# Decoder layer on one core: 32x32 turns on VectorE in place of turns on TensorE

## The chip, the cores and the metric

The kernel runs on one core of a Trainium2 chip. The metric is the device time of one execution in microseconds. A core has five engines with queues of their own, each working in order: TensorE (PE, with its weight loads as PEld), VectorE (DVE), ScalarE (ACT), GpSimd (POOL), and SyncE (SP), which only issues transfers. The engines wait for each other through semaphores.

## What is computed

One post-norm decoder layer over x of 4 batches x 512 rows x 512 features:

```
x1 = layernorm(x + attention(x))
x2 = layernorm(x1 + cross(x1, context))
y  = layernorm(x2 + ffn(x2))
```

- attention: q, k, v = silu(x W). Linear attention in chunks of 128 rows with a decay per head, 16 heads of 32 features. Its output o is multiplied by a sigmoid gate, then each head is divided by the root of the mean of its 32 squares (the head norm), then multiplied by norm_w and Wo.
- cross: from the context (4 x 512 x 256) a query and a key per context row, softmax over query.key, and x_m = x1 times the transpose of that attention.
- ffn: gate and up projections to 1536 features with weights rounded to 8 bits, silu(gate) * up, and the projection down.

## The kernel before, in words

P = 128, B = 4 batches, C = 4 row tiles, K = G = 4 feature tiles (a group g is 4 heads, J = 4), KC = 2 context tiles, FT = 12 inner tiles. f32 matmuls are made of three products of a high and a low part: ACT copies a PSUM bank to the high part, DVE subtracts it for the low part.

**Order.** Nothing is planned at run time: lists written out by hand give the order of stages, and each engine runs the list and does its own part of each stage. `heads(b, nb)` is the list of the attention phase for batch b, with the projections of the next group or batch mixed in; `outputs_and_values` follows it; both run in a loop over batches 0 to 2. `last_batch()` is the same for batch 3, with the cross stages of batch 0 (marked "X") between its own. Then the feed-forward phase makes one pass per batch: 12 inner tiles and 4 down tiles, with `X_STAGES[f]`, the cross stages of the next batch, after tile f. DVE and POOL run the passes with a `tail` after tile 0: the statistics and the output normalisation of the pass before.

**Head norm, per group.** DVE writes the gated output `og` = (tanh + 1) * o, features on partitions (L1540). ACT squares it into `osq` (L1226). PE multiplies with `head_rows`, a 0/1 matrix, which sums the squares of a head over its 32 partitions and turns the result to rows on partitions (stage "ss", L1389, into bank 4). DVE adds eps (L1546), POOL raises to the power -0.5 (L1142). ACT spreads the 16 factors over 512 columns (stage "wide", L1249), PE turns them back by four 128x128 transposes into bank 5 (stage "heads_back", L1402), DVE multiplies `og` (L1551). ACT and DVE split the product into `ot_hi` (L1256) and `ot_lo` (L1556) for the output matmuls (L1417). ACT's tanh of the next gate (L1242) stands behind `ot_hi` in its queue; PE's turns of k (L1360) need bank 5, so they wait for that tanh.

**Weight preparation.** Nine "prep" stages per batch round the feed-forward weights: two DVE ops (L1493, L1496), two POOL ops (L1119, L1125).

**Cross stages.** "ctx": PE turns the context by 8 transposes (L704) from `cn`, ACT and DVE split it (`ct_hi`, `ct_lo`, L829). "qk": query and key matmuls (L689) with bias. "en" and "soft": scores, minimum (L882), exp (L636), division. "x1t": PE turns an x1 tile by 4 transposes (L704), split into `x1t_hi`, `x1t_lo`. "at": the same for the attention. "xm": x_m matmuls (L689), then x2 and its statistics on DVE. "x2t": turns of x2.

**Inner tiles.** PE makes gate and up (L768), ACT the tanh (L655), DVE `tu` and `fu` (L920, L925) and in pass 0 also scales `wdn` (L929), ACT `fu_hi` (L649), POOL `fu_lo` (L583). A tile needs the `fu` of two tiles before. The output normalisation of the last row tile (L934) waits for POOL's rstd (L555), which POOL makes in its `tail`, behind `fu_lo` of tile 0.

**Transfers.** SP issues all that matter: `load_ctx` (L520, 512 KB in one load) after PE has turned the context before, `load_x1` (L525), the stores of x1 (L1025) and of the output (L516). For the second batch `load_ctx(1)` is issued after the stores of x1.

Of the kernel before, what the change touches and what calls it, by code (L numbers as in the profile page):

```python
# [38 lines left out]
I32 = mybir.dt.int32  # L39
# [25 lines left out]
XP_USES = 24  # L65
# [9 lines left out]
def build(nc, x, ctx_in, ld, wq, wk, wv, wo, wg1, wg2, nw, xwq, xbq, xwk, xbk,  # L75
# [4 lines left out]
    ctx_t = ctx_in.rearrange("b (t p) d -> b p t d", p=P)  # L80
    gate_t = gate_w.rearrange("(k p) f -> k p f", p=P)
# [3 lines left out]
    with ExitStack() as top:  # L85
# [21 lines left out]
        with ExitStack() as ph:  # L107
# [27 lines left out]
            head_rows = s1("head_rows", [P, J])  # L135
# [5 lines left out]
            og = s1("og", [P, 2, N])  # L141
            osq = s1("osq", [P, C, P])
            rs_wide = osq
# [4 lines left out]
            xy = s1("xy", [P, C, D])  # L148
            ss_e = s1("ss_e", [P, G, C * J])
# [17 lines left out]
            diff_i = osq[:, 0, :].bitcast(I32)  # L167
            diff = osq[:, 1, :]
# [14 lines left out]
            ident_zero, head_rows_step, wg1_zero = sem("ident_zero"), sem("head_rows_step"), sem("wg1_zero")  # L183
# [12 lines left out]
            state_step, sq_ready, ss_ps, ss_done = sem("state_step"), sem("sq_ready"), sem("ss_ps"), sem("ss_done")  # L196
            rs_ready, rs_wide_done, bc_ps, bc_done = sem("rs_ready"), sem("rs_wide_done"), sem("bc_ps"), sem("bc_done")
# [46 lines left out]
            def heads(b, nb):  # L244

                st = []
                for g in range(G):
# [12 lines left out]
                    if g >= 1:  # L260
                        st.append(("wide", b, g - 1))
# [3 lines left out]
                    if g >= 1:  # L265
                        st.append(("heads_back", b, g - 1))
# [8 lines left out]
                    st += [("gated", b, g), ("k_turned",) + later, ("prep", b, (1, 3, 4, 6)[g])]  # L275
                return st

            def outputs_and_values(b, nb):

                g = G - 1  # L280
                return [("v", nb, 0), ("ss", b, g), ("g1", nb), ("wide", b, g), ("v", nb, 1), ("prep", b, 7),
                        ("v", nb, 2), ("heads_back", b, g), ("ot", b, g), ("v", nb, 3), ("out", b, 0), ("stats", b, 0), ("prep", b, 8),
                        ("out", b, 1), ("stats", b, 1), ("norm", b, 0), ("out", b, 2), ("stats", b, 2), ("norm", b, 1),
                        ("out", b, 3), ("stats", b, 3), ("norm", b, 2), ("norm", b, 3)]
# [9 lines left out]
            def last_batch():  # L294
# [7 lines left out]
                    ("X", "qk"), ("ss", b, g - 1), ("scores", b, g), ("probs", b, g), ("state", b, g), ("prep", b, 5),  # L302
                    ("wide", b, g - 1), ("X", "en", 0, 1), ("heads_back", b, g - 1), ("values", b, g, 0),
                    ("values", b, g, 1), ("X", "soft", 0, 1), ("ot", b, g - 1), ("values", b, g, 2), ("gate", b, g),
                    ("values", b, g, 3), ("prep", b, 6), ("gated", b, g),
                    ("X", "x1t", 0, 1), ("ss", b, g), ("X", "en", 2, 3), ("X", "soft", 2, 3), ("wide", b, g),
                    ("prep", b, 7), ("X", "x1t", 2, 3), ("heads_back", b, g), ("ot", b, g), ("X", "at", 0, 1),
# [25 lines left out]
            def run_loads(sp, stage, first_loads, later_loads, loop):  # L333
# [15 lines left out]
        with ExitStack() as ph:  # L349
# [5 lines left out]
            cn = s2("cn", [P, C, CTX])  # L355
            xw_hi = s2("xw_hi", [P, 2, KC, P], F32R)
# [26 lines left out]
            down_b = s2("down_b", [P, D])  # L383

# [7 lines left out]
            sc_step, sqrt_done, scales_done, wdn_done = sem("sc_step"), sem("sqrt_done"), sem("scales_done"), sem("wdn_done")  # L392
            xp_ps, xp_done, xhi_done, exp_done = sem("xp_ps"), sem("xp_done"), sem("xhi_done"), sem("exp_done")
# [27 lines left out]
            def x1t_use(t):  # L421
# [4 lines left out]
                     + [AT + m for m in range(C)] + [X2T + t for t in range(C)])  # L426

# [4 lines left out]

            def xp(b, n):
                if first_x(b):
                    return bank[n % 2 if n < EN0 else n % 4]
                return bank[6 + n % 2]

            def xp_result(b, n):
                return XP_USES * b + n + 1

            def xp_free(b, n):
                return XP_USES * b + n + 1

            def xp_read(b, n):
                return 2 + XP_USES * b + n + 1

            def xhi(b, n):
                return len(HIGHS) * b + HIGHS.index(n) + 1
# [47 lines left out]
            def sync_phase2(sp):  # L496
# [29 lines left out]

                def loop():

                    load_ctx(1)
# [6 lines left out]
                    load_x1(1)  # L536
                    for i in range(B):
                        if i + 2 < B:
                            load_ctx(i + 2)
                            load_x1(i + 2)  # L540
# [5 lines left out]
                return first_loads, later_loads, loop  # L546
# [54 lines left out]
            def scalar_phase2(act):  # L601
# [7 lines left out]
                def x_stage(b, st):  # L609
# [7 lines left out]
                    elif st[0] == "squares":  # L617
                        act.wait_ge(og_done, 1 + B * G)
                        act.wait_ge(prep_done, 1 + B * PREP)
                        for n in range(*share(SQ_ACT, SQ, st[1])):  # L620
                            dst, w = sq_piece(n)
                            nc.scalar.activation(dst, w, ACT.Square).then_inc(sq_act, 1)
                    elif st[0] == "ctx":
# [44 lines left out]
            def tensor_phase2(pe):  # L668
# [38 lines left out]
                def x_stage(b, st):  # L707
# [9 lines left out]
                    elif st[0] == "norms":  # L717
                        column_norms()
                    elif st[0] == "ctx":
# [880 lines left out]
```

## Time and profile before

| what | value |
|---|---|
| median of 3 runs | 679.79 us (677.73 to 680.32) |
| the profiled execution's own time | 677.62 us |
| its span, first to last instruction | 675.9 us |
| mean granted PE clock | 0.995 of full speed |
| busy share of the span | PE 96%, PEld 62%, DVE 56%, POOL 47%, ACT 33% |
| chain that ended last | PE 89%, DVE 4%, ACT 2%, issue 2% |

The three runs differ by 0.4%. The profiled execution is the one that all rows come from; its span leaves out 1.7 us around the instructions. A high busy share over the whole span is a mean over stages, so it has to be read again by stage. In the attention phase a batch takes 73.8 us, in the feed-forward phase a pass takes 86 us; between 290 and 354 us both phases overlap.

### The profile page before, as it was taken

The numbers are of one execution on the slowest core, as the hardware profiler recorded it, in microseconds if no ns is written. First come the engines' busy times: TensorE is split into PE (matmuls) and PEld (weight loads), VectorE is DVE, ScalarE is ACT, GpSimd is POOL, SyncE is SP. The second block draws the span as 40 slices with busy tenths as digits, with TensorE's granted clock in tenths as the row PEclk, the third lists the DMA queues.
The fourth block names the chain that finished last, engine by engine and source line by source line (L and its number), as shares of the span: only waits on it lengthen the run. The fifth ranks groups of instructions, "written<-read, shape, count | busy, mean of one in ns | idle before, by whom it ended". The sixth has DMA issues, their size and how long they took to land.

```text
span 675.9 us, 12334 instructions
## 1 busy us (share of the span) xinstructions
PE 645.6 (96%) x4689; PEld 421.8 (62%) x4700; DVE 379.5 (56%) x725; ACT 224.6 (33%) x442; POOL 315.0 (47%) x323
## 2 busy tenths in 40 slices
PE   3999999999999999987989999999999999999996
PEld 2877687777876787765755555555554556544444
DVE  3654627553565536567777754467554675535434
ACT  5433430444124421355624521135211353103310
POOL 1967544757364645845633323343233432325333
PEclk9999999999999999998999999999999999999998
DMA  6413212321133103621031011020010100001001
GB/s 207 135 49 111 79 32 93 109 79 45 55 101 100 55 16 104 164 80 32 16 129 59 1 26 38 32 62 0 16 47 19 44 0 0 0 16 48 0 1 62
DMA packets 29391, 38.19 MB, mean 57 GB/s; under 512 B 8880, under 2 KB 13232, under 8 KB 29360
## 3 DMA queue, kind: packets, MB, share of 16 engines
q1 hardware_dynamic: 27584, 37.25, 17.7%
q10 hardware_dynamic: 1776, 0.53, 0.3%
q8 instruction: 19, 0.31, 0.2%
q14 instruction: 12, 0.10, 0.1%
HBM read 29.39 MB, written 8.39 MB: 56 GB/s over the span
## 4 chain that ended last, share of the span: by engine, by line
PE 89%; DVE 4%; ACT 2%; issue 2%; DMA 1%; POOL 1%; ACTq 0%; DVEq 0%; POOLq 0%; SPq 0%
PE bank L768 22%; PE bank L1314 14%; PE bank L782 12%; PE bank L689 10%; PE bank L1325 6%; PE bank L1417 6%; PE bank L704 3%; PE bank L1279 3%; PE bank L1350 3%; PE bank L1389 2%; PE bank L1284 2%; PE bank L1360 1%; PE bank L1334 1%; PE bank L1300 1%; PE bank L1402 1%
## 5 line engine op out<-in xcount | busy, mean ns | idle before, releaser
L768 PE MATMUL bank<-x2t_hi,wgu 128*128 128x512 f16 x384 | 145.7, 379 | 0.8 <-DVE fu L925 0.8
L768 PE MATMUL bank<-x2t_lo,wgu 128*128 128x512 f16 x384 | 145.5, 379 | 0.0
L583 POOL TENSOR_TENSOR fu_lo<-fu,fu_hi 128x512 f16<-128x512 f32 x48 | 55.8, 1163 | 135.2 <-ACT fu_hi L649 135.0
L1119 POOL TENSOR_TENSOR raw<-raw,magic 128x512 f32<-128x512 f32 x36 | 46.1, 1281 | 76.5 <-DVE magic L1496 76.5
L782 PE MATMUL bank<-wdn,fu_lo 128*128 128x512 bf16 (+1 forms) x204 | 73.5, 366 | 0.6
L655 ACT ACTIVATE th<-bank,tanh_scale 128x512 f32<-128x512 f32 x48 | 33.0, 688 | 119.6 <-PE bank L768 119.6
L782 PE MATMUL bank<-wdn,fu_hi 128*128 128x512 bf16 (+1 forms) x193 | 69.3, 366 | 0.0
L768 PEld LDWEIGHTS bank<-x2t_hi,wgu 128*128 128x128 f16 x384 | 37.5, 98 | 46.9 <-issue 3.5
L768 PEld LDWEIGHTS bank<-x2t_lo,wgu 128*128 128x128 f16 x384 | 37.6, 98 | 41.7
L920 DVE SCALAR_TENSOR_TENSOR tu<-th,bank 128x512 f32<-128x512 f32 x48 | 32.9, 686 | 35.6 <-ACT th L655 35.6
L1142 POOL TENSOR_TENSOR rs<-ss_e,neg_half 128x16 f32<-128x16 f32 x16 | 48.0, 3002 | 1.2 <-DVE ss_e L1546 1.1
L925 DVE SCALAR_TENSOR_TENSOR fu<-bank,fuse_scale,tu 128x512 f32<-128x512 f32 x48 | 36.0, 751 | 15.3 <-PE bank L768 15.0
L1517 DVE TENSOR_TENSOR probs<-bank,decay 128x512 f32<-128x512 f32 x64 | 39.7, 684 | 5.8 <-PE bank L1350 4.4
L552 POOL TENSOR_TENSOR ve<-mv,eps_tile 128x1 f32<-128x1 f32 x32 | 9.6, 301 | 56.7 <-DVE mv L942 40.9
L963 DVE TENSOR_TENSOR y<-bank,down_b 128x512 f32<-128x512 f32 x15 | 10.4, 692 | 44.8 <-PE bank L782 44.8
L1219 ACT ACTIVATE qf<-bank 128x512 f32<-128x512 f32 x16 | 9.6, 598 | 74.9 <-PE bank L1314 74.7
L649 ACT ACTIVATE fu_hi<-fu 128x512 f16<-128x512 f32 x48 | 29.9, 622 | 13.2 <-DVE fu L925 13.2
L782 PEld LDWEIGHTS bank<-wdn,fu_hi 128*128 128x128 f16 x204 | 20.0, 98 | 21.4 <-issue 0.8
L782 PEld LDWEIGHTS bank<-wdn,fu_lo 128*128 128x128 f16 x204 | 20.0, 98 | 20.6
L1314 PE MATMUL bank<-xt_hi,wq_hi 128*128 128x512 f32 x64 | 27.2, 425 | 5.9 <-DVE wq_lo L1430 5.9
L1125 POOL TENSOR_TENSOR wgu<-raw,magic 128x512 f32 (+1 forms) x24 | 30.9, 1287 | 3.8 <-POOL raw L1119 3.3
L1551 DVE TENSOR_TENSOR og<-og,bank 128x512 f32<-128x512 f32 x16 | 11.0, 686 | 31.3 <-PE bank L1402 31.3
(195 smaller groups left out, 1438.7 us busy)
## 6 DMA issues: line engine op xcount, KB each, us to landing
xy<-in_x_dram SPq DMA_DIRECT2D x32, 256.0 KB, 3.6
x_scratch<-xy SPq DMA_DIRECT2D x16, 256.0 KB, 2.1
x1n<-x_scratch SPq DMA_DIRECT2D x16, 256.0 KB, 2.8
out_dram<-y SPq DMA_DIRECT2D x16, 256.0 KB, 2.0
raw<-in_L_ffn_gate_w_dram SPq DMA_DIRECT2D x12, 256.0 KB, 2.7
raw<-in_L_ffn_up_w_dram SPq DMA_DIRECT2D x12, 256.0 KB, 2.7
raw<-in_L_ffn_down_w_dram SPq DMA_DIRECT2D x12, 256.0 KB, 2.6
cn<-in_ctx_dram SPq DMA_DIRECT2D x4, 512.0 KB, 4.9
```

Source lines behind the costliest of these rows:

```text
L583: nc.gpsimd.tensor_tensor(fu_lo[:, f, :], fu[:, f % 2, :], fu_hi[:, f, :], ALU.subtract).then_inc(flo_done, 1)
L655: nc.scalar.activation(th[:, f % 2, :], bank[f % 2][:], ACT.Tanh, scale=tanh_scale[:, f:f + 1]).then_inc(th_done, 1)
L689: mm = nc.tensor.matmul(out_, a(k), bb(k), start=(k == 0 and q == 0), stop=(k == len(ks) - 1 and q == 2))
L768: mm = nc.tensor.matmul(bank[first_bank + f % 2][:], wgu[:, w, k, f * P:(f + 1) * P], xt[:, k, :], start=(k + q == 0), stop=(k == K - 1 an ...
L782: mm = nc.tensor.matmul(bank[4 + t % 2 + h][:, cols], fa[:, f, t * P:(t + 1) * P], wdn[:, f, cols], start=(f + q == 0), stop=(f == FT - 1 ...
L925: nc.vector.scalar_tensor_tensor(out=fu[:, f % 2, :], in0=bank[2 + f % 2][:], scalar=fuse_scale[:, f:f + 1], in1=tu[:, f % 2, :], op0=ALU. ...
L1119: nc.gpsimd.tensor_tensor(piece, piece, magic[:, r % 2, :], ALU.add).then_inc(raw_added, 1)
L1142: nc.gpsimd.tensor_tensor(rs[:, g, :], ss_e[:, g, :], neg_half[:], ALU.pow).then_inc(rs_ready, 1)
L1314: mm = nc.tensor.matmul(bank[n % 2][:], wt["w" + name][:, k, g * P:(g + 1) * P], xt[:, k, :], start=(k + i == 0), stop=(k == K - 1 and i = ...
L1325: mm = nc.tensor.matmul(bank[n % 2][:], xt[:, k, t * P:(t + 1) * P], wt["wv"][:, k, :], start=(k + i == 0), stop=(k == K - 1 and i == 2))
L1417: mm = nc.tensor.matmul(bank[6 + c % 2][:], ot[:, k, c * P:(c + 1) * P], wt["wo"][:, k, :], start=(k + i == 0), stop=(k == K - 1 and i == 2))
L1517: nc.vector.tensor_tensor(probs[:, :, j, :], bank[SC_BANK[j]][:].rearrange("p (c s) -> p c s", c=C), decay[:, g, j, :].unsqueeze(1).to_bro ...
```

## The change

**Head norm.** The turned tiles come from DVE's transpose, which turns each 32x32 block within 32 partitions and 32 columns. In "gated" DVE turns `og` into `ogt` right after writing it: then the 32 features of a head lie side by side in a row. ACT squares `ogt`; in the new stage "norm_factors", after "k_turned", DVE sums each 32 squares (a reduction) and adds eps, POOL raises to -0.5. In "turned_back", where "heads_back" stood, DVE multiplies `ogt` by the factor of each 32 columns (a broadcast of `rs`) and turns it back into `og`. "ss" and "wide" are gone, PE has no part in the norm, and `og` is one buffer instead of two, free when `ot_lo` of the group before is written.

**Cross stages of batches 1 to 3** (batch 0 keeps its turns on PE). Context and x1 are loaded so that 32x32 blocks land transposed as blocks; DVE turns each block in place ("ctx_turn", "x1_turn"), and ACT and DVE split from SBUF. "x1t" now goes by feature tiles. x1 is loaded twice: by rows for the sum with x_m, in blocks for the turn. `load_ctx(1)`, `load_x1(1)` and the first block load of x1 are issued within the last batch's list.

```
-XP_USES = 24
+XP_FIRST = 24
+XP_LATER = 18
...
+    ctx_blocks = ctx_in.rearrange("b (r s) (k q e) -> b q s k r e", s=HD, q=J, e=HD)
+    x1_blocks = x1_dram.rearrange("t p d -> (t p) d").rearrange("(b r s) (k q e) -> b k q s r e", b=B, s=HD, q=J, e=HD)
...
-            og = s1("og", [P, 2, N])
-            osq = s1("osq", [P, C, P])
-            rs_wide = osq
+            og = s1("og", [P, N])
+            ogt = s1("ogt", [P, C * J, HD])
+            osq = s1("osq", [P, C * J, HD])
...
-                        st += scores + [("ss", b, g - 1)] + q
+                        st += scores + q
...
-                    if g >= 1:
-                        st.append(("wide", b, g - 1))
...
-                        st.append(("heads_back", b, g - 1))
+                        st.append(("turned_back", b, g - 1))
...
-                    st += [("gated", b, g), ("k_turned",) + later, ("prep", b, (1, 3, 4, 6)[g])]
+                    st += [("gated", b, g), ("k_turned",) + later, ("norm_factors", b, g), ("prep", b, (1, 3, 4, 6)[g])]
...
+                    elif st == ("X", "en", 2, 3):
+                        second_ctx()
+                    elif st == ("X", "x2t", 2, 3):
+                        second_x1()
...
-            X_STAGES = [[("ctx",)], [], [("qk",)], [("en", 0, 1), ("soft", 0, 1)], [("x1t", 0, 1)],
-                        [("en", 2, 3), ("soft", 2, 3)], [("x1t", 2, 3)],
-                        [("at", 0, 1)], [("at", 2, 3)], [("xm", 0)], [("xm", 1)], [("xm", 2), ("xm", 3)],
-                        [("x2t", 0, 1)], [("x2t", 2, 3)], [], []]
+            X_STAGES = [[("ctx_turn",)], [("ctx",)], [("qk",)], [("en", 0, 1), ("soft", 0, 1)], [],
+                        [("en", 2, 3), ("soft", 2, 3), ("x1_turn", 0)], [("x1_turn", 1), ("x1t", 0)],
+                        [("at", 0, 1), ("x1_turn", 2), ("x1t", 1)],
+                        [("at", 2, 3), ("x1_turn", 3), ("x1t", 2), ("x1t", 3)], [("xm", 0)], [("xm", 1)],
+                        [("xm", 2), ("xm", 3)], [("x2t", 0, 1)], [("x2t", 2, 3)], [], []]
...
                 def load_ctx(b):
-                    sp.wait_ge(xp_ps, xp_result(b - 1, CT + KC - 1))
-                    sp.dma_start(cn[:], ctx_t[b]).then_inc(cn_loaded, 16)
+                    if b == 1:
+                        sp.wait_ge(xp_ps, xp_result(0, CT + KC - 1))
+                    else:
+                        sp.wait_ge(ct_done, KC * (b - 1))
+                    for q in range(J):
+                        for k in range(KC):
+                            sp.dma_start(cnb[q * HD:(q + 1) * HD, k, :].rearrange("s (r e) -> s r e", e=HD),
+                                         ctx_blocks[b, q][:, k]).then_inc(cn_loaded, 16)
+
+                def load_x1_blocks(b):
+                    if b == 1:
+                        sp.wait_ge(wo_ps, 1 + B * C)
+                    else:
+                        sp.wait_ge(x1t_done, K * (b - 1))
...
+                    for k in range(K):
+                        for q in range(J):
+                            sp.dma_start(x1b[q * HD:(q + 1) * HD, k, :].rearrange("s (r e) -> s r e", e=HD),
+                                         x1_blocks[b, k, q]).then_inc(x1b_loaded[k], 16)
...
+                    elif st[0] == "ctx_turn":
+                        dve.wait_ge(cn_loaded, 16 + 16 * J * KC * b)
+                        for k in range(KC):
+                            nc.vector.transpose(cnb[:, k, :], cnb[:, k, :]).then_inc(ct_turned, 1)
+                    elif st[0] == "x1_turn":
+                        k = st[1]
+                        dve.wait_ge(x1b_loaded[k], 16 * J * b)
+                        nc.vector.transpose(x1b[:, k, :], x1b[:, k, :]).then_inc(x1_turned, 1)
...
+                        else:
+                            dve.wait_ge(ot_done, b * G + g)
...
+                        nc.vector.transpose(ogt[:].rearrange("p t e -> p (t e)"), og[:]).then_inc(ogt_ready, 1)
-                    elif name == "ss":
+                    elif name == "norm_factors":
...
+                        nc.vector.tensor_reduce(ss_raw[:, g, :], osq[:], AX_X, ALU.add).then_inc(ss_summed, 1)
...
-                    elif name == "heads_back":
+                    elif name == "turned_back":
...
+                        nc.vector.tensor_tensor(ogt[:], ogt[:], rs[:, g, :].unsqueeze(2).to_broadcast([P, C * J, HD]),
+                                                ALU.mult).then_inc(ogt_scaled, 1)
+                        dve.wait_ge(ogt_scaled, b * G + g + 1)
+                        nc.vector.transpose(og[:], ogt[:].rearrange("p t e -> p (t e)")).then_inc(bc_done, 1)
```

## Rows read from the trace of the kernel before

**Rows 1.** The page's part 1: busy us, share of the span, instructions.

```profile
PE 645.6 (96%) x4689; PEld 421.8 (62%) x4700; DVE 379.5 (56%) x725; ACT 224.6 (33%) x442; POOL 315.0 (47%) x323
```

**Rows 2.** Busy us of each engine by stretch, then PE clock, DMA share, GB/s.

```profile
110.20:184.00 73.80, 73.57 (x729) 55.61 (x729) 40.28 (x83) 23.61 (x49) 42.52 (x35) 1.00 0.25 75
...
290.00:353.70 63.70, 53.92 (x478) 40.96 (x479) 48.01 (x106) 30.26 (x60) 32.08 (x33) 0.97 0.18 59
```

The five numbers with a count are PE, PEld, DVE, ACT and POOL.

**Rows 3.** Chain that ended last, batch 1: start us, us, what.

```profile
121.72 0.98 PE bank L1389 x8
...
128.87 0.44 PE bank L1402 x4
```

**Rows 4.** DVE's timeline, batch 1, groups 2 to 3: start us, us, op.

```profile
146.51 0.68 DVE L1540 SCALAR_TENSOR_TENSOR og<-gt,bank 128x512 f32<-128x512 f32 x1
...
152.33 0.19 DVE L1527 COPY state<-bank 128x32 f32<-128x32 f32 x1 [1.64 <-PE bank L1371]
...
153.46 0.43 DVE L1496 TENSOR_SCALAR magic<-magic 128x512 f32<-128x512 f32 x1
155.68 0.69 DVE L1551 TENSOR_TENSOR og<-og,bank 128x512 f32<-128x512 f32 x1 [1.79 <-PE bank L1402]
157.06 0.94 DVE L1556 TENSOR_TENSOR ot_lo<-og,ot_hi 128x512 fp32r<-128x512 f32 x1 [0.70 <-ACT ot_hi L1256]
158.48 0.69 DVE L1540 SCALAR_TENSOR_TENSOR og<-gt,bank 128x512 f32<-128x512 f32 x1 [0.47 <-PE bank L1284]
...
159.08 0.42 DVE L1493 TENSOR_SCALAR magic<-raw 128x512 uint32<-128x512 uint32 x1
```

In brackets stands the idle time before the op and what ended it.

**Rows 5.** Groups of instructions, ACT and POOL: busy us, mean ns, idle before.

```profile
L1226 ACT ACTIVATE osq<-og 128x512 f32<-128x512 f32 x16 | 10.1, 632 | 15.9 <-DVE og L1540 15.9
...
L1142 POOL TENSOR_TENSOR rs<-ss_e,neg_half 128x16 f32<-128x16 f32 x16 | 48.0, 3002 | 1.2 <-DVE ss_e L1546 1.1
```

**Rows 6.** Timeline of DVE, then of PE, in the overlap stage.

```profile
311.95 0.69 DVE L882 TENSOR_REDUCE nmax<-bank 128x1 f32<-128x512 f32 x1 [0.74 <-PE bank L689]
313.23 0.69 DVE L882 TENSOR_REDUCE nmax<-bank 128x1 f32<-128x512 f32 x1 [0.59 <-PE bank L689]
...
321.96 0.49 PE L689 MATMUL bank<-att_hi,x1t_hi 128*128 128x512 f32 x1 [1.00 <-DVE att_lo L829]
```

**Rows 7.** Start of pass 1: chain of waits (first row), DVE's timeline, PE's.

```profile
438.02 0.87 PE bank L704 x8
...
443.91 1.25 DVE L934 TENSOR_SCALAR y<-y,mv,rstd 128x512 f32<-128x512 f32 x1 [3.74 <-POOL rstd L555]
445.08 1.28 DVE L829 TENSOR_TENSOR ct_lo<-bank,ct_hi 128x512 fp32r<-128x512 f32 x2
446.28 0.67 DVE L920 SCALAR_TENSOR_TENSOR tu<-th,bank 128x512 f32<-128x512 f32 x1
446.99 0.75 DVE L925 SCALAR_TENSOR_TENSOR fu<-bank,fuse_scale,tu 128x512 f32<-128x512 f32 x1
...
446.49 0.49 PE L689 MATMUL bank<-ct_hi,xw_hi 128*128 128x512 f32 x1 [0.69 <-DVE ct_lo L829]
```

**Rows 8.** Start of pass 0: PE's timeline, DVE's, and the chain of waits.

```profile
352.64 1.09 PE L704 MATMUL bank<-ident,cn 128*128 128x128 f32 x8 [3.33 <-DMA cn<-in_ctx_dram]
...
352.41 0.34 DVE L929 TENSOR_SCALAR wdn<-wdn,back 128x512 bf16<-128x512 bf16 x1
...
357.95 1.13 DVE L929 TENSOR_SCALAR wdn<-wdn,back 128x512 bf16<-128x512 bf16 x1
...
360.64 2.79 PE bank L689 x12
```

**Rows 9.** Before x_m in pass 1: DVE's timeline, and the chain of waits.

```profile
476.82 1.29 DVE L829 TENSOR_TENSOR att_lo<-bank,att_hi 128x512 fp32r<-128x512 f32 x2 [0.26 <-ACT att_hi L604]
...
480.04 2.81 PE bank L689 x12
```

**Rows 10.** DMA issues (KB each, median us to landing), and SP's own timeline.

```profile
raw<-in_L_attn_Wg_dram SPq DMA_DIRECT2D x8, 64.0 KB, 3.8
...
18.40 0.43 SPq L1008 DMA_DIRECT2D raw<-in_L_attn_Wg_dram  x1
```

**Rows 11.** Columns as in rows 2, two short stretches.

```profile
310.00:312.00 2.00, 2.00 (x8) 1.71 (x8) 1.26 (x4) 0.29 (x1) 1.48 (x2) 0.57 0.04 4
349.00:353.00 4.00, 0.67 (x5) 0.37 (x4) 2.70 (x9) 0.00 (x0) 0.81 (x1) 1.00 0.79 257
```

More of the change, by code:

```diff
@@ L148, in build @@
             xy = s1("xy", [P, C, D])
+            ss_raw = s1("ss_raw", [P, G, C * J])
             ss_e = s1("ss_e", [P, G, C * J])
@@ L426, in build @@
                      + [AT + m for m in range(C)] + [X2T + t for t in range(C)])
+            HIGHS_LATER = ([CT + k for k in range(KC)] + [QK, QK + 1, x1t_use(0), AT, AT + 1, x1t_use(1), AT + 2, AT + 3,
+                                                          x1t_use(2), x1t_use(3)] + [X2T + t for t in range(C)])
             EN0 = KC + 2
@@ L431, in first_x, with xp_use @@
                 return isinstance(b, int) and b == 0
+            TURNS = [CT + k for k in range(KC)] + [x1t_use(t) for t in range(C)]
+            LATER = [n for n in range(XP_FIRST) if n not in TURNS]
+            def xp_use(b, n):
+                if first_x(b):
+                    return n
+                return XP_FIRST + XP_LATER * (b - 1) + LATER.index(n)
             def xp(b, n):
@@ L622, in x_stage @@
                             nc.scalar.activation(dst, w, ACT.Square).then_inc(sq_act, 1)
+                    elif st[0] == "ctx" and not first_x(b):
+                        act.wait_ge(xp_ps, turned_free(b))
+                        for k in range(KC):
+                            act.wait_ge(ct_turned, KC * (b - 1) + k + 1)
+                            nc.scalar.activation(ct_hi[:, k, :], cnb[:, k, :], ACT.Copy).then_inc(xhi_done, 1)
+                    elif st[0] == "x1t" and not first_x(b):
+                        for k in st[1:]:
+                            act.wait_ge(x1_turned, K * (b - 1) + k + 1)
+                            nc.scalar.activation(x1t_hi[:, k, :], x1b[:, k, :], ACT.Copy).then_inc(xhi_done, 1)
                     elif st[0] == "ctx":
@@ L718, in x_stage @@
                         column_norms()
+                    elif st[0] in ("ctx", "x1t") and not first_x(b):
+                        pass
                     elif st[0] == "ctx":
-                        if isinstance(b, int):
-                            pe.wait_ge(xw_done, 2)
-                            pe.wait_ge(qkv_done, QKV_USES * B)
-                        pe.wait_ge(cn_loaded, 16 * (b + 1))
+                        pe.wait_ge(xw_done, 2)
+                        pe.wait_ge(qkv_done, QKV_USES * B)
+                        pe.wait_ge(cn_loaded, 16)
                         for k in range(KC):
@@ L868, in x_stage @@
                         finish_scales()
+                    elif st[0] == "ctx_turn":
+                        dve.wait_ge(cn_loaded, 16 + 16 * J * KC * b)
+                        for k in range(KC):
+                            nc.vector.transpose(cnb[:, k, :], cnb[:, k, :]).then_inc(ct_turned, 1)
[3 more added lines that the diff above has]
+                        nc.vector.transpose(x1b[:, k, :], x1b[:, k, :]).then_inc(x1_turned, 1)
+                    elif st[0] == "ctx" and not first_x(b):
+                        for k in range(KC):
+                            dve.wait_ge(xhi_done, xhi(b, CT + k))
+                            nc.vector.tensor_tensor(ct_lo[:, k, :], cnb[:, k, :], f32v(ct_hi[:, k, :]), ALU.subtract
+                                                    ).then_inc(ct_done, 1)
+                    elif st[0] == "x1t" and not first_x(b):
+                        for k in st[1:]:
+                            dve.wait_ge(xhi_done, xhi(b, x1t_use(k)))
+                            nc.vector.tensor_tensor(x1t_lo[:, k, :], x1b[:, k, :], f32v(x1t_hi[:, k, :]), ALU.subtract
+                                                    ).then_inc(x1t_done, 1)
                     elif st[0] == "ctx":
@@ L1255, in stage @@
                         act.wait_ge(wo_ps, 1 + b * C)
-                        nc.scalar.activation(ot_hi[:, g, :], og[:, g % 2, :], ACT.Copy).then_inc(oth_done, 1)
+                        nc.scalar.activation(ot_hi[:, g, :], og[:], ACT.Copy).then_inc(oth_done, 1)
                 run(act, stage, *scalar_phase2(act))
```

130 lines of the change are left out of this document (56 added, 74 removed).

## The prediction, made before the changed kernel ran

> **What bounds the kernel now.** I read the page's engine shares first: PE is busy 96% of the span [rows 1]. A share is an average, so next the busy times by stage: in one batch of the attention phase PE is busy 73.57 of 73.80 us, but where the last batch overlaps the feed-forward phase it is busy 53.92 of 63.70 and DVE 48.01 [rows 2]. So in the first stage PE work taken away is time, as long as no other engine's chain becomes longer than what is left; in the second DVE's order sets the pace and less PE work gives nothing. Then the chain of waits, for what a removed piece costs in PE's stream (matmul durations overlap, the chain's pieces do not): 0.98 us for one group's sums of squares (L1389), 0.44 for its four turns back (L1402) [rows 3]. Last DVE's timeline, because each removed PE piece becomes work in DVE's queue.
>
> **Attention phase, PE.** 14 of the 16 groups lie in the PE-bound stage (four in each of three batches, two in the last): 14 x (0.98 + 0.44) = 19.9 us off PE.
>
> **Attention phase, DVE.** One step of DVE, from one group's gating (`og`, L1540) to the next, takes 158.48 - 146.51 = 11.97 us, of which DVE idles 1.64 + 1.79 + 0.70 + 0.47 us [rows 4]. The first, second and last wait are for PE; they shrink as needed. The 0.70 (ACT's `ot_hi`) stays. Added per step: the turn out (0.69 + 0.03 handover), the wait for ACT's Square, now between two DVE pieces (0.63 + 0.03, row L1226 [rows 5]), the reduction (0.69, as L882 [rows 6], + 0.03), the turn back (0.69 + 0.03), and 0.1 because the product now reads two SBUF tiles, as does `ot_lo`, 0.94 in [rows 4]. Sum 2.92. The new step cannot be shorter than 11.97 - 3.90 + 2.92 = 10.99, while PE's own falls to 11.97 - 1.42 = 10.55. DVE is 0.44 too long, and PE feels it: ACT's gate tanh stands behind `ot_hi`, PE's turns of k wait for that tanh. This is a step with two weight-preparation pieces; a piece is two ops of 0.43 [rows 4], and a step with one has slack (10.1 against 10.55), as has the step with the x tiles, where PE has more to do. Steps with two: two in each of three batches, one in the last: 7 x 0.44 = 3.1 us given back. POOL's pow (3.00 us [rows 5]) starts after the reduction and ends before DVE has finished probs and state, so it stays covered; without that cover it would add its 3 us to a step. Net 16.8 us.
>
> **The price of a turn.** No row shows DVE turning 32x32 blocks. Fastest 128x512 row: 0.43 (L1493 [rows 4]); slowest: 1.25 (L934, while POOL works [rows 7]). I take 0.69, because the nearest rows in kind, one pass over 512 f32 columns, take 0.68 to 0.69 [rows 4, 6].
> The Trainium skill, "VectorE: DVE Perf Modes", section "The three transpose paths", gives 311 ns for VectorE on a 128x128 bf16 tile; scaled to 512 columns by the rows' 1.04 ns a column (`og` against `state`, [rows 4]) that is an estimate of 0.71, and would lengthen the sum by under 1 us.
>
> **Overlap stage (last batch).** Here DVE's order ends last: its `att_lo` releases the x_m matmuls at 321.96 [rows 6]. Added on that path, after group 2's gating: turn back of group 2 and its handover, 0.8; turn out of group 3, which holds ACT's next copies, 0.72; its reduction, 0.72; turn back of group 3, 0.8. Gone: the two waits for PE before `nmax`, 0.74 + 0.59 [rows 6]. Net 1.7 us lost, and the PE work of groups 2 and 3 saves nothing.
>
> **Feed-forward, x1.** The eight turns of two x1 tiles cost what eight turns on L704 cost, 0.87 [rows 7]; two such per batch, three batches: 5.2 us. The DVE side moves next to the attention turns. After `att_lo` (476.82 + 1.29) come the last turn (0.69), and two x1 low parts (0.80 each, two SBUF sources, between 0.69 and 0.94 [rows 4]): 480.4, while x_m wants to start at 480.04 [rows 9]. So about 0.35 is lost each time: net 4.2 us.
>
> **Feed-forward, context.** For the first pass the load goes out early: PE's wait of 3.33 for it and its 1.09 of turns go [rows 8]. Now DVE carries it: `wdn` ends at 352.75, two turns 1.3, tu and fu 1.4, next `wdn` 0.3 to 1.1, two low parts 1.3: 357.1 to 357.9, and the query/key matmuls started at 360.64 before [rows 8]. Gain 3.2 us. **For the next two passes the context part is a loss.** There DVE stands 3.74 us at the output normalisation, waiting for POOL's rstd, which stands behind `fu_lo` (L583) [rows 7]; the new turns are queued behind this wait, and their low parts behind tile 1 as well. Removing 0.87 of PE turns moves that wait to 443.04; + 1.25 (L934), + 1.3 turns, + 1.4 tu and fu, + 1.3 low parts = 448.3, where before the matmuls started at 446.49 after an idle 0.69 [rows 7]. Loss 1.8 x 2 = 3.6 us.
>
> **Transfers.** 8 context and 16 x1 block loads per batch, 512 runs of 128 B each. SP issues such a load in 0.43 us [rows 10], which holds up the last two x1 stores by some 7 us; nothing waits for these yet. The Wg loads have the same shape for half their number; the group's median to landing is 3.8 us [rows 10]. Loads of later passes go out a pass ahead. Only the first x1 set is close: it goes out about when the first inner tile starts, and its last turn is due some 40 us later (476.82 less 438.02 [rows 7, 9]). If the 16 overlap, as I expect, it costs nothing.
> The Trainium skill, "DMA: Bandwidth & Descriptors", section "Specifications", says that transfers under 512 B fall below line rate because the engine must read, modify and write. By it these loads go slowly; whether it shows depends on the 40 us.
>
> **Clock.** PE is granted 1.00 through its 3.33 us stand at 349 to 353, but 0.57 at 310 to 312, after a thinner stretch [rows 11]. The new stands before the query/key matmuls, about 3.4 us each, resemble the first. I count 0, with up to 2 us per stand in the range.
>
> **Sum.** 16.8 - 1.7 + 4.2 + 3.2 - 3.6 = 18.9 us. The profiled execution took 677.62 us (span 675.9, 1.7 around it), so 658.7. The median of the runs is 679.79, 0.3% above; I predict 659.
>
> **Rivals.**
> *All covers hold:* DVE fits everywhere, overlap stage and waits cost nothing. 14 groups 19.9, x1 5.2, context turns 3 x 0.87, load wait 3.33: 31.0, giving 647. For it: DVE is busy 40.28 of 73.80 [rows 2]. Against it: two in-order waits on ACT in each step. Chance 0.12.
> *A turn takes two passes (slower):* 4-byte data at twice 0.69. Each further 0.68 costs 2 turns in 7 steps, 9.5; 0.7 in three steps with x tiles and 0.9 in the last step, 3.0; four turns in the overlap stage, 2.7; two before each of three query/key starts, 4.1; about two before each x_m, 3.8: 23.1 in all. 658.7 + 23.1 = 682. Place: DVE's queue; it decides from about 1.25 us a turn, where 34 turns on the path have used up the 18.9. For it: no row shows the op, and 1.25 lies inside the bounds. Against: every one-pass row is near 0.69. Chance 0.10.
> *Short runs land one after the other:* 16 x 3.8 = 61 us [rows 10] against 40: DVE stands at its x1 turn, PE with it, 18 to 21 us in the first pass only (later passes have a pass more): 678, no change. Against it: an SP load of this kind was issued in 0.43 with others in flight [rows 10]. Chance 0.06.
> The rule of the Trainium skill on transfers under 512 B ("DMA: Bandwidth & Descriptors", "Specifications") would work in this place.
> *More is given back than I count:* steps with one preparation piece also run late, and the clock falls in the new stands: 14 steps x 0.4 and 2 x 2 us more: 659 + 7 to 9 = 667. Chance 0.14.
> The forecast itself, 652 to 664: 0.58.
>
> **Chances and range.** A measurement of this kernel tells about 0.5% from no change, 3.4 us. Faster: forecast, first and last rival, less a little of the last rival's tail: 0.82. Same: the one-after-the-other case and turns near 1.25: 0.10. Slower: 0.08. The range reaches from just under the first rival's time to where two-pass turns begin to cancel the gain: 645 to 676.
>
> **What would show it.** Right: no matmuls on L1389's and L1402's successors; a gating-to-gating step of 10.5 to 11 us with DVE idle mostly on ACT; DVE turns near 0.69; PE idle of about 3 us before the query/key matmuls of passes two and three, released by `ct_lo`; x_m late by a few tenths; no PE wait for the context load. Wrong: turns over 1.2 us, DVE waiting on a block load, or the attention step still at 12 us. The forecast fails if DVE's queue has other waits than those in these rows.

## The result, and the profile after

The changed kernel takes 686.64 us (median of 4 runs, 683.98 to 687.16) where the kernel before took 679.05 beside it: ratio 1.0104, 95% interval 1.007 to 1.0138. It is 1.0% slower; I had predicted 659 us. Line numbers of this part are those of the changed kernel where nothing else is said; its gating is L1587, turn L1591, product L1603, turn back L1606.

The page of after, part 1 and the chain's shares by engine:

```profile
PE 632.8 (92%) x4436; PEld 401.6 (59%) x4436; DVE 447.8 (65%) x786; ACT 213.2 (31%) x426; POOL 323.7 (47%) x323
...
PE 72%; DVE 18%; ACT 4%; issue 3%; POOL 1%; DMA 1%; ACTq 0%; DVEq 0%; POOLq 0%
```

PE was relieved as planned: 12.8 us less busy than in [rows 1]. The span grew all the same, and 18% of the chain is now DVE's. The windows view says where. Columns as in [rows 2]; the first row is one batch of the attention phase, the other two are stretches of 4.5 us around twelve matmuls each (query projection; query/key of pass 1):

```profile
111.49:188.35 76.86, 71.35 (x682) 52.34 (x681) 56.52 (x95) 20.53 (x45) 44.83 (x35) 0.96 0.23 72
...
137.10:141.60 4.50, 4.50 (x23) 3.32 (x27) 3.93 (x8) 1.40 (x5) 3.02 (x1) 0.63 0.06 23
...
453.80:458.30 4.50, 4.47 (x13) 3.34 (x14) 2.00 (x3) 0.69 (x1) 1.92 (x2) 0.62 0.60 95
```

A batch took 73.80 us with 40.28 of DVE in it [rows 2]; now 76.86 with 56.52. PE stands 5.5 us of it, and behind some of these stands the granted clock falls: in the two short stretches it averages 0.63 and 0.62, between its two levels of 1.2 GHz (0.5) and 2.4. DVE's timeline of one step, from the gating of group 0 to that of group 1 in batch 1, answers to [rows 4]:

```profile
121.43 0.69 DVE L1587 SCALAR_TENSOR_TENSOR og<-gt,bank 128x512 f32<-128x512 f32 x1 [2.04 <-PE bank L1356]
...
127.92 0.53 DVE L1574 SCALAR_TENSOR_TENSOR state<-state,qdec,bank 128x32 f32<-128x32 f32 x2
128.37 0.89 DVE L1537 TENSOR_SCALAR magic<-raw 128x512 uint32<-128x512 uint32 x1
129.29 1.43 DVE L1540 TENSOR_SCALAR magic<-magic 128x512 f32<-128x512 f32 x1
130.65 1.49 DVE L1603 TENSOR_TENSOR ogt<-ogt,rs 128x512 f32<-128x512 f32 x1
132.17 0.71 DVE L1606 STREAM_TRANSPOSE og<-ogt 128x512 f32<-128x512 f32 x1
133.58 1.67 DVE L1610 TENSOR_TENSOR ot_lo<-og,ot_hi 128x512 fp32r<-128x512 f32 x1 [0.70 <-ACT ot_hi L1329]
135.47 0.69 DVE L1587 SCALAR_TENSOR_TENSOR og<-gt,bank 128x512 f32<-128x512 f32 x1 [0.22 <-DVE ot_lo L1610]
```

The step is 135.47 - 121.43 = 14.04 us, not 10.99. The turn costs what I counted (0.71 against 0.69). Old acquaintances do not: the two magic ops took 0.42 and 0.43 [rows 4] and here 0.89 and 1.43; `ot_lo` 1.67; the product 1.49. POOL's timeline over the same stretch:

```profile
124.53 3.17 POOL L1225 TENSOR_TENSOR rs<-ss_e,neg_half 128x16 f32<-128x16 f32 x1 [2.33 <-DVE ss_e L1598]
127.68 1.29 POOL L1202 TENSOR_TENSOR raw<-raw,magic 128x512 f32<-128x512 f32 x1
129.16 1.28 POOL L1208 TENSOR_TENSOR wgu<-raw,magic 128x512 f32 x1 [0.19 <-POOL raw L1202]
130.40 1.19 POOL L1219 TENSOR_TENSOR qd<-qf,qdec 128x384 f32<-128x384 f32 x1
131.56 1.71 POOL L1202 TENSOR_TENSOR raw<-raw,magic 128x512 f32<-128x512 f32 x1
133.44 1.26 POOL L1208 TENSOR_TENSOR wgu<-raw,magic 128x512 f32 x1 [0.18 <-POOL raw L1202]
```

Lay one fence on the other: from 127.68 POOL works almost without a break on large tiles, and each slow op of DVE lies beside such an op. Over all groups, by what POOL did meanwhile: the second magic op takes 0.43 alone or beside POOL's small statistics ops (11 times), 0.43 beside the pow alone (15 times), 1.39 to 1.46 beside the weight piece's second op (10 times, in 7 the query decay follows within it); `ot_lo` 0.68 to 0.69 alone, up to 1.68 beside an add. The gating, probs and the turns stay at 0.69, 0.68 and 0.71 whatever POOL does. So not the pow slows DVE: it occupies POOL for 3.17 us, and POOL's two adds of the weight piece, which could run beside probs, come out beside the next magic ops; what stands behind them in POOL's queue, the query decay and the second piece's adds, comes out beside the product and `ot_lo`.

The slow ops do not run at a lower rate; they end as if they had waited for POOL's op. The product and `ot_lo` end 0.55 us behind the POOL op that was running when they began (130.65 + 1.49 against 130.40 + 1.19; 133.58 + 1.67 against 133.44 + 1.26), the magic ops 0.28 to 0.29 (129.29 + 1.43 against 129.16 + 1.28): each time 0.13 to 0.14 less than the op takes alone. All 44 lengthened magic ops, products and `ot_lo` of this trace fit that. The op that begins later is the one that waits. In batch 0 a product began 0.16 us ahead of an add, kept its 0.68, and the add took 1.67 for 1.29:

```profile
96.23 0.68 DVE L1603 TENSOR_TENSOR ogt<-ogt,rs 128x512 f32<-128x512 f32 x1
```

```profile
96.39 1.67 POOL L1202 TENSOR_TENSOR raw<-raw,magic 128x512 f32<-128x512 f32 x1 [0.36 <-DVE magic L1540]
```

The kernel before shows it too. Its `ot_lo` in [rows 4] (157.06 + 0.94) ends 0.54 us behind this add:

```profile
156.18 1.28 POOL L1125 TENSOR_TENSOR wgu<-raw,magic 128x512 f32 x1 [0.18 <-POOL raw L1119]
```

How that reaches PE, in the chain of waits:

```profile
129.29 1.43 DVE magic L1540
130.72 1.43 DVE ogt L1603
132.15 0.02 issue
132.17 0.72 DVE og L1606
132.90 0.02 issue
132.92 0.04 ACT ot_hi L1329
...
133.46 0.59 ACT gt L1323
134.04 0.04 issue
134.09 0.90 PE bank L1432 x3
134.99 2.02 PE bank L1422 x32
137.01 4.55 PE bank L1386 x12
```

The gate's tanh (L1323) stands behind `ot_hi` on ACT, PE's turns of k (L1432) behind the tanh, as foreseen; the waits view counts 15.5 us in 11 such stands. The query projection behind it takes 4.55 us; the one at 111.49, at a granted clock of 1.00, takes 2.72.

Feed-forward, the start of pass 1, DVE's timeline (answers to [rows 7]):

```profile
445.29 0.52 DVE L1017 TENSOR_SCALAR y<-y,mv,rstd 128x512 f32<-128x512 f32 x1
448.68 1.25 DVE L1017 TENSOR_SCALAR y<-y,mv,rstd 128x512 f32<-128x512 f32 x1 [2.87 <-POOL rstd L604]
449.85 1.29 DVE L936 STREAM_TRANSPOSE cn<-cn 128x512 f32<-128x512 f32 x2
...
452.42 1.28 DVE L944 TENSOR_TENSOR ct_lo<-cn,ct_hi 128x512 fp32r<-128x512 f32 x2
```

and the first of PE's matmuls that waited for it, in PE's timeline:

```profile
453.83 0.49 PE L747 MATMUL bank<-ct_hi,xw_hi 128*128 128x512 f32 x1 [3.26 <-DVE ct_lo L944]
```

The turns are queued behind the wait for POOL's rstd, and PE stands 3.26 us, both as predicted. The loads are no matter (DMA issues, KB each, us to landing):

```profile
x1b<-x_scratch SPq DMA_DIRECT2D x48, 64.0 KB, 2.5
```

### The profile page after: what moved, and what is told of

Same layout as the page of the kernel before. It is cut to its first block, busy times and chain, and to the rows that moved or that the text cites. A ratio compares the mean times of both kernels' runs of the same rounds, so it can differ in the third digit from the quotient of the medians.

```text
span 685.4 us, 11874 instructions
## 1 busy us (share of the span) xinstructions
PE 632.8 (92%) x4436; PEld 401.6 (59%) x4436; DVE 447.8 (65%) x786; ACT 213.2 (31%) x426; POOL 323.7 (47%) x323
## 4 chain that ended last, share of the span: by engine, by line
PE 72%; DVE 18%; ACT 4%; issue 3%; POOL 1%; DMA 1%; ACTq 0%; DVEq 0%; POOLq 0%
PE bank L832 21%; PE bank L846 12%; PE bank L747 10%; PE bank L1386 8%; PE bank L1397 6%; PE bank L1466 6%; DVE probs L1561 3%; DVE magic L1540 2%; DVE ogt L1603 2%; PE bank L1422 2%; DVE magic L1537 2%; PE bank L762 2%; PE bank L1351 1%; PE bank L1406 1%; DVE ogt L1591 1%
## 5 line engine op out<-in xcount | busy, mean ns | idle before, releaser
L846 PE MATMUL bank<-wdn,fu_hi 128*128 128x512 bf16 (+1 forms) x204 | 73.5, 367 | 0.0
L1202 POOL TENSOR_TENSOR raw<-raw,magic 128x512 f32<-128x512 f32 x36 | 50.3, 1398 | 20.2 <-DVE magic L1540 20.2
L1008 DVE SCALAR_TENSOR_TENSOR fu<-bank,fuse_scale,tu 128x512 f32<-128x512 f32 x48 | 36.0, 751 | 12.3 <-PE bank L832 10.9
L1046 DVE TENSOR_TENSOR y<-bank,down_b 128x512 f32<-128x512 f32 x15 | 10.4, 692 | 45.1 <-PE bank L846 45.1
L1386 PE MATMUL bank<-xt_hi,wq_hi 128*128 128x512 f32 x64 | 29.0, 453 | 6.1 <-DVE wq_lo L1479 6.1
L747 PE MATMUL bank<-att_hi,x1t_hi 128*128 128x512 f32 x64 | 26.8, 418 | 1.5 <-DVE att_lo L893 0.9
```

Source lines behind the costliest of these rows:

```text
L747: mm = nc.tensor.matmul(out_, a(k), bb(k), start=(k == 0 and q == 0), stop=(k == len(ks) - 1 and q == 2))
L846: mm = nc.tensor.matmul(bank[4 + t % 2 + h][:, cols], fa[:, f, t * P:(t + 1) * P], wdn[:, f, cols], start=(f + q == 0), stop=(f == FT - 1 ...
L1008: nc.vector.scalar_tensor_tensor(out=fu[:, f % 2, :], in0=bank[2 + f % 2][:], scalar=fuse_scale[:, f:f + 1], in1=tu[:, f % 2, :], op0=ALU. ...
L1202: nc.gpsimd.tensor_tensor(piece, piece, magic[:, r % 2, :], ALU.add).then_inc(raw_added, 1)
L1386: mm = nc.tensor.matmul(bank[n % 2][:], wt["w" + name][:, k, g * P:(g + 1) * P], xt[:, k, :], start=(k + i == 0), stop=(k == K - 1 and i = ...
```

## Experiments

**1, 2. Each part alone.** `norm_alone` is the kernel before with the hunks of the head norm, `ff_alone` with those of the feed-forward phase.

```diff
 norm_alone, against after
-            X_STAGES = [[("ctx_turn",)], [("ctx",)], [("qk",)],
+            X_STAGES = [[("ctx",)], [], [("qk",)],
 ff_alone, against after
-                    st += [("gated", b, g), ("k_turned",) + later, ("norm_factors", b, g), ...]
+                    st += [("gated", b, g), ("k_turned",) + later, ("prep", b, (1, 3, 4, 6)[g])]
```

> The kernel before with the head norm's part of the change alone. My theory: the whole loss sits in the attention phase, where the trace of after reaches its first feed-forward tile 9.8 us later than before (355.46 against 345.69), so this kernel takes about 679 + 10 = 689 us (686 to 692) and its first inner tile starts near 355. Rival, the feed-forward part carries the loss: 679 or less.

> The kernel before with the block loads and VectorE turns of the feed-forward phase alone. My theory: from the trace of after, pass 0 is 4.1 us shorter and passes 1 and 2 are 1.9 and 2.0 longer, so no change, 679 us (677 to 681), with stands of PE before the query/key matmuls of passes 1 and 2 of about 3.3 us. Rival, the loads or turns disturb the phase more when the attention part is as it was: 684 or more.

Measured: 687.34 us, ratio 1.0125 (1.0088 to 1.0162), and 676.25 us, ratio 0.9971 (0.9958 to 0.9984). The second lies just under its range. The loss is the head norm's, all of it; the feed-forward part gains 0.3%. Slow magic ops and 14 us steps are there in `norm_alone` as in after. In `ff_alone` PE stands as long before the query/key matmuls of pass 1 (3.27 us) as in after, yet the matmuls behind differ: ns min/median/max, `ff_alone` first, then after:

```profile
L748 PE MATMUL bank<-ct_hi,xw_hi x4: 395/396/494, 444.4 to 446.6; 128*128 128x512 f32 x4
```

```profile
L747 PE MATMUL bank<-ct_hi,xw_hi x4: 494/626/628, 453.8 to 457.3; 128*128 128x512 f32 x4
```

In pass 2 of `ff_alone` the stand is 3.27 us again, and the granted clock over the 4.5 us behind it is 0.62; in pass 1 it is 1.00. So the same stand was followed by a fall of the clock or not within one kernel, and no run here shows what decides it.

**3. The weight piece in front of the gating.**

```diff
-                    st += [("gated", b, g), ("k_turned",) + later, ("norm_factors", b, g), ("prep", b, (1, 3, 4, 6)[g])]
+                    st += [("prep", b, (1, 3, 4, 6)[g]), ("gated", b, g), ("k_turned",) + later, ("norm_factors", b, g)]
```

> After, with the preparation piece at the end of each group moved in front of the gating, so that POOL's two adds of that piece run beside DVE work that reads PSUM (gating) or turns, not beside the next piece's magic ops, the product and ot_lo. Amount of work unchanged. My theory (POOL's adds slow DVE operations whose operands all lie in SBUF, and pow pushes the adds onto them): magic falls back to 0.43 each, one-piece steps lose their slow product and ot_lo, two-piece steps keep the slow product of the second piece; steps of 14 become about 12.5, one-piece steps about 11.5; 3 to 4 us per batch, 676 us (671 to 682). Rival, DVE simply has too many microseconds of its own in its queue: 687 plus or minus 2, since no operation is removed.

Measured: 669.9 us, ratio 0.987 (0.9844 to 0.9897), below my range. No operation is gone, and 16 us are: the rival of an overfull queue is out. Steps of 14.0 became 12.0 and 12.7. The first magic op is at 0.423 on average (after: 0.566); the second (0.668; after: 0.704) and `ot_lo` (1.118; after: 1.188) still suffer from a group's second piece.

**4. ACT's order.**

```diff
                         if c == C - 1:
                             st.append(("gate", b, g))
+                            if g >= 1:
+                                st.append(("ot", b, g - 1))
                         st.append(("values", b, g, c))
-                        if c == 1 and g >= 1:
-                            st.append(("ot", b, g - 1))
```

> After, with ACT's gate tanh of a group ahead of the copy ot_hi of the group before it (ACT's order only). In after, PE's turns of k wait for that tanh 15.5 us in all. My theory: DVE's own queue sets the step (it idles only 0.7 + 0.7 + 0.2 us of 14), so the wait moves to another place and the time stays, 685 us (682 to 688). Rival, ACT's in-order queue is the cause: most of the 15.5 us come back, about 672.

Measured: 691.55 us, ratio 1.019 (1.0162 to 1.0218): outside my range, on the far side from the rival. Steps keep their 13.9 to 14.1 us, so DVE's queue sets them; the waits view of this kernel shows where PE stands instead of at the tanh:

```profile
PE bank L1406 <- ACT kn L1317: 12.2, 3, 4.1
PE bank L1442 <- ACT kn L1317: 7.2, 4, 2.0
```

PE runs ahead to ACT's scaled copies of k, which now stand behind the late `ot_hi`: 19.4 us of stands for 15.5. The stretch from a batch's last gating to the next batch's first grew from 34.3 to 36.9. The profiled run is the longest of five (695.06, the others 690.79 to 691.95), so a part of this may be its own. Why the stretch became longer and not merely moved was not followed up.

**5. One piece per group**, the second pieces of a batch moved to the output stage.

```diff
-                        st.append(("prep", b, (2, 5)[g // 2]))
...
+                    piece = g + 1 if nb is not None else (1, 3, 4)[g]
+                    st += [("prep", b, piece), ("gated", b, g), ("k_turned",) + later, ("norm_factors", b, g)]
...
-                return [("v", nb, 0), ("g1", nb), ("v", nb, 1), ("prep", b, 7),
-                        ("v", nb, 2), ("turned_back", b, g), ("ot", b, g), ("v", nb, 3), ("out", b, 0), ...
+                return [("v", nb, 0), ("g1", nb), ("v", nb, 1), ("turned_back", b, g), ("ot", b, g), ("prep", b, 5),
+                        ("v", nb, 2), ("prep", b, 6), ("v", nb, 3), ("prep", b, 7), ("out", b, 0), ...
```

The last lines also bring the last group's turn back and split forward, ahead of a v stage; what that does by itself was not tried. In the last batch one second piece stays where it was.

> After, with one preparation piece per group in front of the gating, and the two second pieces of a batch moved into the output stage. Same work as in after, but POOL's adds now run beside the gating, the turn and the reduction in every step. My theory (collisions of POOL's adds with DVE operations that have all operands in SBUF): magic and ot_lo return to 0.43 and 0.69, steps of 12.6 and 12.0 in the run before this one become 10.5 to 11, so PE's work sets them; the output stage takes no longer; 4 us per batch less than with the pieces only moved in front of the gating (669.9): 658 us (652 to 665). Rival, the chain gating, turn, Square, reduction, pow, product, turn, ot_hi, ot_lo is itself too long for a step: steps stay near 12, 667 to 671.

Measured: 665.68 us, ratio 0.983 (0.9811 to 0.9849), just outside both ranges. DVE's timeline in one step:

```profile
122.93 1.50 DVE L1604 TENSOR_TENSOR ogt<-ogt,rs 128x512 f32<-128x512 f32 x1
...
125.87 0.69 DVE L1611 TENSOR_TENSOR ot_lo<-og,ot_hi 128x512 fp32r<-128x512 f32 x1 [0.70 <-ACT ot_hi L1330]
126.48 0.42 DVE L1538 TENSOR_SCALAR magic<-raw 128x512 uint32<-128x512 uint32 x1
126.93 0.43 DVE L1541 TENSOR_SCALAR magic<-magic 128x512 f32<-128x512 f32 x1
127.28 0.68 DVE L1588 SCALAR_TENSOR_TENSOR og<-gt,bank 128x512 f32<-128x512 f32 x1
127.99 0.71 DVE L1592 STREAM_TRANSPOSE ogt<-og 128x512 f32<-128x512 f32 x1
129.40 0.69 DVE L1597 TENSOR_REDUCE ss_raw<-osq 128x16 f32<-128x512 f32 x1 [0.70 <-ACT osq L1309]
```

POOL's timeline of the same step:

```profile
122.86 1.02 POOL L1220 TENSOR_TENSOR qd<-qf,qdec 128x384 f32<-128x384 f32 x1
127.44 1.28 POOL L1203 TENSOR_TENSOR raw<-raw,magic 128x512 f32<-128x512 f32 x1 [3.56 <-DVE magic L1541]
128.90 1.30 POOL L1209 TENSOR_TENSOR wgu<-raw,magic 128x512 f32 x1 [0.18 <-POOL raw L1203]
```

The adds now lie beside gating, turn and reduction, and all three keep their price; in these steps magic and `ot_lo` are back at 0.43 and 0.69. Steps are 11.2 and 10.4 us; PE is busy throughout both, and the chain of waits stays on PE in the first and on DVE's ops, with ACT's two between them, in the second: the two queues are about level. What I missed: the query decay (122.86) still doubles the product, the step with the x tiles takes 13.4 (12.9 in experiment 3), and the four pieces in the output stage lengthen that stretch from 34.2 to 35.3.

**6. The context ahead of the rstd wait**: turns and low parts in one stage, done before the last tile's normalisation.

```diff
-            X_STAGES = [[("ctx_turn",)], [("ctx",)], [("qk",)],
+            X_STAGES = [[("ctx_turn",), ("ctx",)], [], [("qk",)],
...
-                        if f == 0 and i > 0:
-                            tail(i - 1)
                         if i + 1 < B:
                             for st in X_STAGES[f]:
                                 x_stage(i + 1, st)
+                        if f == 0 and i > 0:
+                            tail(i - 1)
```

> After, with the context's turns and low parts ahead of the wait for POOL's rstd at the pass start (in one stage, before the last tiles' normalisation). My theory: the stands of 3.3 us before the query/key matmuls of passes 1 and 2 were DVE's turns queued behind that wait; they go, and with them the slow matmuls that follow them; 4 to 5 us in each of two passes, 1 to 2 in pass 0: 686.6 becomes 676 (673 to 680), and tile 2 to tile 3 of passes 1 and 2 falls from 8.5 to below 7. Rival, the turned block is late for its own sake (ACT's copy and DVE's inner work): 1 to 3 us in all, 684.

Measured: 676.4 us, ratio 0.9982 (0.997 to 0.9994), against 1.0104 for after. No wait on `ct_lo` is left among PE's; passes 1 and 2, from the first tile's tanh to the next pass's, are 83.0 and 83.1 us against 88.1 and 88.2 in after: the stand and the slow matmuls behind it, 5 us each. The 1 to 2 us expected in pass 0 did not come.

**7. x1 ahead.**

```diff
-                        [("en", 2, 3), ("soft", 2, 3), ("x1_turn", 0)], [("x1_turn", 1), ("x1t", 0)],
-                        [("at", 0, 1), ("x1_turn", 2), ("x1t", 1)],
-                        [("at", 2, 3), ("x1_turn", 3), ("x1t", 2), ("x1t", 3)], [("xm", 0)], ...
+            [("x1_turn", 0), ("x1_turn", 1)], [("en", 2, 3), ("soft", 2, 3), ("x1t", 0)],
+            [("x1_turn", 2), ("x1_turn", 3), ("x1t", 1)],
+            [("at", 0, 1), ("x1t", 2), ("x1t", 3)], [("at", 2, 3)], [("xm", 0)], ...
```

> After, with x1's turns and splits one to two stages earlier, so that nothing of x1 stands behind the last att_lo. My theory: x_m starts 0.5 to 1 us earlier in each of three passes: 684.5 (682 to 687), hardly to be told from after. Rival, x1's low parts were not what x_m waited for, or the earlier turns delay tu and fu of their tiles: 687 or more.

Measured: 683.82 us, ratio 1.0112 (1.0085 to 1.0138): not to be told from after. The trace agrees with the small size: from the tanh of the fifth inner tile to that of the twelfth, passes 1 and 2 take 33.0 us against 33.4 in after and 34.7 before.

**8. Experiments 5, 6 and 7 together**, the edit being their three diffs.

> After, with the three reorderings together: one preparation piece per group, the context ahead of the rstd wait, x1 ahead. If each cost is what I take it for they add up, since they lie in different stages: 658 - 10 - 2 = 646 us (640 to 655), faster than both kernels. Rival, gains are not additive because the clock or another queue takes over: 655 to 662.

Measured: 653.35 us (653.05 to 653.88), ratio 0.9647 (0.9631 to 0.9663), with every part of the change kept: faster than both kernels. From `one_piece` to here the two feed-forward reorderings bring 12.3 us, the 12 expected; the miss against 646 is that of experiment 5.

**9, 10. POOL's adds and its pow, each by itself**, all orders and waits as in after.

```diff
 half_adds
-    nc.gpsimd.tensor_tensor(piece, piece, magic[:, r % 2, :], ALU.add)
+    nc.gpsimd.tensor_tensor(piece[:, 0:16], piece[:, 0:16], piece[:, 0:16], ALU.mult)
-    nc.gpsimd.tensor_tensor(dst, piece, magic[:, r % 2, :], ALU.subtract)
+    nc.gpsimd.tensor_tensor(dst, piece, piece, ALU.mult)
 pow_as_product
-    nc.gpsimd.tensor_tensor(rs[:, g, :], ss_e[:, g, :], neg_half[:], ALU.pow)
+    nc.gpsimd.tensor_tensor(rs[:, g, :], ss_e[:, g, :], neg_half[:], ALU.mult)
```

> After, with POOL's first operation of each weight piece on 16 of its 512 columns (and both as products of the piece with itself, so that all numbers stay finite): the weights' rounding is left out, every wait, every order and every instruction of DVE stays. My theory (POOL's adds slow DVE's operations while both run): POOL works about 1.2 us less per piece, so about half of the 3 us that DVE loses in a step comes back: steps of 14 become about 12.3, 675 us (670 to 681), with mean magic near 0.5 and ot_lo near 0.8. Rival, DVE's queue is too long by itself, whatever POOL does: 687 plus or minus 2.

> After, with POOL's power of the head norm's factors replaced by a product of the same shape, so that POOL has some 2.5 us less per group: the head norm's root is left out, nothing else differs. My theory: the power itself slows nothing (DVE's magic beside it takes 0.43), but it holds POOL's adds until DVE is at the next magic, the product and ot_lo; without it the adds of a group's last piece run beside probs, which read PSUM: magic at 0.43 to 0.5, one-piece steps lose their slow operations, two-piece steps keep a slow product: 672 us (667 to 679). Rival, the power was covered and its length does not matter: 687 plus or minus 2.

Measured: 668.25 us, ratio 0.9838 (0.9811 to 0.9865), and 671.21 us, ratio 0.9886 (0.986 to 0.9912). DVE's instructions are the same in number, order and shape as in after, and less work on POOL alone takes 18 and 15 us off: the rival of an overfull queue and that of a covered pow are both out. Steps of 14.0 became 11.8 to 12.1 and 12.4 to 12.8. The first came out below its range: in its two-piece steps `ot_lo` (0.69, where I had expected 0.8) and the product (0.68) are wholly free, while the magic ops stay slow (0.60 and 0.56 on average over all pieces, where I had expected 0.5). In the second POOL's timeline shows the adds of a group's last piece (121.94 on) moved forward by the shorter op, beside probs, and those of the second piece still late:

```profile
121.00 0.48 POOL L1225 TENSOR_TENSOR rs<-ss_e,neg_half 128x16 f32<-128x16 f32 x1 [2.33 <-DVE ss_e L1598]
121.94 1.29 POOL L1202 TENSOR_TENSOR raw<-raw,magic 128x512 f32<-128x512 f32 x1 [0.46 <-DVE magic L1540]
123.42 1.30 POOL L1208 TENSOR_TENSOR wgu<-raw,magic 128x512 f32 x1 [0.19 <-POOL raw L1202]
...
128.36 1.27 POOL L1208 TENSOR_TENSOR wgu<-raw,magic 128x512 f32 x1 [0.18 <-POOL raw L1202]
```

All 36 second magic ops are at 0.43 there; `ot_lo`, beside the 128.36 add, is still at 1.70, and the query decay, moved forward too, now lies beside a first magic op per two-piece step (1.02 to 1.15, 7 of 36).

## Why the prediction was wrong

Prediction and profiled run differ by 687.16 - 658.7 = 28.5 us. The traces divide it so:

- **The DVE step: 17.6 us, the term that failed.** "The new step cannot be shorter than 10.99" added DVE's ops at the prices of [rows 4]. The six two-piece steps of three batches take 13.93 on average: 2.94 more each. Of it 1.46 are the two magic ops (0.89 + 1.43 for 0.86), 0.70 the product (1.49 for 0.79) and 0.73 to 0.87 `ot_lo` (1.67 for 0.94 or 0.80). I asked only whether the pow was still covered, and it is; not what POOL does behind it, and beside which of DVE's ops. The clue stood in [rows 4]: `ot_lo` at 0.94. I read it as the price of two SBUF sources; alone it takes 0.68 to 0.69, and that 0.94 began 0.40 us before the end of a POOL add (156.18 to 157.46). A second clue stood in the prediction: L934 at 1.25 "while POOL works"; the same op takes 0.52 elsewhere (445.29 above). The price of an op was that of its neighbourhood, and the change altered the neighbourhood.
- **Steps with x tiles and the batch's last stretch: 2.6 us.** Three x steps average 13.56 against 14.37 - 1.42 = 12.95; they vary (12.56, 14.72, 13.39), the long one with the slow projection shown above. The stretches from last to first gating came out at 34.3 for 34.0: right.
- **Overlap stage: 4.2 us.** From its first gating to x_m it lost 3.5 where I had 0.7 gained (two groups off PE, 1.7 for DVE's order). Its steps are 13.55, 14.60 and 14.70: the same slow ops. This share was not tried by itself, but moving the pieces in front of the gating, which moves them here too, shortens the stretch from 57.6 to 54.6 (before: 54.1).
- **Context of passes 1 and 2: 2.9 us.** Mechanism right, size short: 1.8 lost each predicted, 3.2 measured. The matmuls start 1.7 later in the pass than before. The rest is the clock that I counted at 0: 12 matmuls in 458.28 - 453.83 = 4.45 us for 2.79. It had stood in the range as "up to 2 us per stand". Pass 1 of `ff_alone`, where the clock stayed at 1.00, is 0.4 longer than before: the 1.8 lost less the 1.4 that x1 was to gain.
- **Right within some tenths:** the turn (0.71 for 0.69), x1 (1.3 us gained per pass for 1.4), pass 0 (4.1 for 4.6), transfers at nothing. What the points above leave of the 28.5, 1.2 us, lies in these and in 0.5 us ahead of the first gating.

The rivals: a turn in two passes and loads one after the other did not come. "More is given back than I count" named the place and a fall of the clock, but priced it at 8 us, since it too took DVE's durations as fixed. The mechanism behind the gain was sound: with most of POOL's adds moved off these ops and the context's turns ahead of the rstd wait the same change gives 653.35 us.

The Trainium skill, "GPSIMD Engine Reference", section "Specifications", says that GpSimd shares its SBUF interfaces with VectorE and contends with DVE instructions in a 2-port perf mode or with two SBUF inputs. The trace agrees in kind: product and `ot_lo` have two SBUF inputs, the magic ops one at 0.43 for 512 columns, and ops on PSUM or with one input at 0.69 stay untouched. That table row names no price; here the later op waits out what is left of the earlier one, which costs a DVE op up to 1.03 us. The pow on 128x16 does not do this: 15 magic ops beside it keep 0.43. I had not weighed that row.

## What to carry to other kernels

When a change moves work between queues, redraw the timelines of all engines that share memory with it: an op's measured duration belongs to the neighbour it ran beside, and what it may lose is the rest of that neighbour's op, so it matters which of the two begins first. A long small op (a pow on 16 columns) can cost nothing itself and still push a neighbour's large ops onto the critical ones. Before giving such a change up, reorder what collides: pieces beside operations on PSUM, turns ahead of a wait rather than behind it.

## What the hardware showed that I had not expected

- POOL's adds on 128x512 tiles and its query decay on 128x384 lengthen DVE's ops that begin beside them, from 0.43 to 1.43 (second magic op), 0.68 to 1.49 (product) and 0.68 to 1.68 (`ot_lo`); a POOL add that begins beside the product is lengthened from 1.29 to 1.71. POOL's pow on 128x16, at 3.05 us more than twice as long as an add, lengthens none of the magic ops beside it.
- A stand of PE of 3.27 us was followed by a granted clock of 1.00 in pass 1 of `ff_alone` and of 0.62 in its pass 2; one of 3.26 by 0.62 in after.
- Loads of 64 KB in runs of 128 B land in 2.5 us (median of the 48 of x1), with no one waiting.
